# Causal mask by TensorE, keys in turns of four heads, and a later bias product in a two-layer transformer kernel

### What does this kernel compute?

```python
# second self attention: 16 heads of 8
wei = einsum('bhtf,bhsf->bhts', q, k) * 128 ** -0.5
wei = softmax(where(tril, wei, -inf), axis=-1)
attn = einsum('bhts,bhsf->bhtf', wei, v)
y = x + layernorm(attn, ln1_g, ln1_b)
# second MoE: 8 experts, top 2
h = relu(einsum('nd,edf->enf', flat, W1) + b1[:, None, :])
eo = einsum('enf,efd->end', h, W2) + b2[:, None, :]
moe = einsum('ne,end->nd', combine, eo)
out = y + layernorm(moe, ln2_g, ln2_b)
```

### What was edited?

The causal mask is added in PSUM: an identity times the mask opens the accumulation of each score chunk, and VectorE reads the masked scores directly. The second self attention's keys are made in groups of four heads, in turn on ScalarE and VectorE, and the scores of a chunk wait for that chunk's keys alone. In the second MoE the transposes of the gate weights and the bias product move to its last step, and `tc_` starts from zero. The down products of expert e wait, in both MoEs, for one addition less.

```diff
@@ tiles
+        ident_r = sb("ident_r", [128, 128], f32r)
+        causal_r = sb("causal_r", [128, SEQ], f32r)
@@ ScalarE (VectorE's heads_of_keys alike, with heads_of_keys(1, 1, 1) and (1, 1, 3))
-                for j in range(4 if call == 0 else 8):
-                    dst, m = (Kblk[:, :, (4 * c + j) * SEQ:(4 * c + j + 1) * SEQ], heads4[:, j:j + 1]) if call == 0 \
-                        else (Kblk[:, :, j * SEQ:(j + 1) * SEQ], heads16[:, j:j + 1])
+                for j in range(4):
+                    h = 4 * c + j
+                    dst, m = Kblk[:, :, h * SEQ:(h + 1) * SEQ], (heads4[:, j:j + 1] if call == 0 else heads16[:, h:h + 1])
...
                     heads_of_keys(1, 0, 0)
+                    heads_of_keys(1, 0, 2)
...
+            sc.activation(ident_r[:, :], ident[:, :], ACT.Identity).then_inc(causal_rounded, 1)
+            sc.activation(causal_r[:, :], mask_causal[:, :], ACT.Identity).then_inc(causal_rounded, 1)
             move_fm([(xn[:, :], "L0_ffn_ln1_g", "L0_ffn_ln1_b")])
@@ VectorE, self attention, shift(p)
-                        later = mask_causal[0:ROWS120, :].unsqueeze(1).broadcast_to([ROWS120, HEADS, SEQ])
-                        v.tensor_tensor(dst, x, by_bank(later), ALU.add).then_inc(s_read, 1)
-                        v.wait_ge(s_read, p + 1)
-                        seq(v.tensor_reduce(neg, keys_of(p, call), AX.X, ALU.max, negate=True))
-                        v.tensor_tensor(keys_of(p, call), keys_of(p, call),
-                                        neg.unsqueeze(2).broadcast_to([ROWS120, HEADS, SEQ]), ALU.add).then_inc(shifted, 1)
+                    seq(v.tensor_reduce(by_bank(neg.unsqueeze(2)), x, AX.X, ALU.max, negate=True))
+                    v.tensor_tensor(dst, x, by_bank(neg.unsqueeze(2).broadcast_to([ROWS120, HEADS, SEQ])), ALU.add) \
+                        .then_inc(shifted, 1)
@@ VectorE, second MoE
+            v.memset(tc_[:, :, :], 0.0).then_inc(dn_added, 1)
             gate(1)
-            v.wait_ge(combT_ps, 1)
-            seq(v.tensor_copy(combT[:, :], PS[0:EXPERTS, 7, 0:TOK]))
-            v.engine_nop().then_inc(combT_ready, 1)
-            v.wait_ge(proj_ps, proj.up())
-            v.tensor_copy(tc_[:, :, :], PS[0:TP, 0, :].rearrange("p (t c) -> p t c", t=TILES)).then_inc(dn_added, 1)
...
+                if not has_next:
+                    v.wait_ge(combT_ps, 1)
+                    v.tensor_copy(combT[:, :], PS[0:EXPERTS, 7, 0:TOK]).then_inc(combT_ready, 1)
                 if not isinstance(e, int) or e:
                     add_expert(e - 1, 1 - par, 1)

             static_and_loop(v, expert1, EXPERTS - 1)
+            v.wait_ge(dn_added, 2 * EXPERTS + 1)
+            v.wait_ge(proj_ps, proj.up())
+            tt(tc_[:, :, :], tc_[:, :, :], PS[0:TP, 0, :].rearrange("p (t c) -> p t c", t=TILES), ALU.add)
             add_expert(EXPERTS - 1, 1, 1)
@@ TensorE, self attention
+                        if p == 0 and call == 1:
+                            pe.wait_ge(qkv_act, 9 + c)
+                            pe.wait_ge(qkv_dve, 6 + c)
+                        if p >= 2 and c == 0:
+                            pe.wait_ge(shifted, first + p - 1)
...
+                        if call == 1:
+                            if p == 0 and c == 0:
+                                pe.wait_ge(causal_rounded, 2)
+                            pe.matmul(PS[0:ROWS120, bank, 0:n].rearrange("p (h k) -> p h k", k=SEQ),
+                                      ident_r[0:ROWS120, 0:ROWS120],
+                                      causal_r[0:ROWS120, :].unsqueeze(1).broadcast_to([ROWS120, HEADS // 2, SEQ]),
+                                      start=True, stop=False)
                         for b in (2 * p, 2 * p + 1):
...
-                                            Kblk[:, b, c * n:(c + 1) * n], start=True, stop=True)
+                                            Kblk[:, b, c * n:(c + 1) * n], start=call == 0, stop=True)
...
                     project_values(1, 0)
-                    scores(0)
-                scores(1)
+                    for c in range(2):
+                        scores(0, (c,))
+                        scores(1, (c,))
@@ TensorE, MoE
-                        pe.wait_ge(dn_added, e + EXPERTS * call + call + 1)
+                        pe.wait_ge(dn_added, e + EXPERTS * call + call)
...
                     up(e, par)
-                    if not isinstance(e, int) or e:
-                        down(e - 1, 1 - par)
-                    if call == 1 and isinstance(e, int) and e == 0:
-
+                    if call == 1 and not has_next:
                         pe.wait_ge(comb_ready, 2)
                         for t in range(TILES):
                             mm = pe.transpose(PS[0:EXPERTS, 7, t * TP:(t + 1) * TP], comb[:, :, t],
                                               ident[0:TP, 0:TP])
                         mm.then_inc(combT_ps, 1)
+                    if not isinstance(e, int) or e:
+                        down(e - 1, 1 - par)
+                    if call == 1 and not has_next:
                         pe.wait_ge(combT_ready, 1)
                         project_once(lambda t: combT[:, t * TP:(t + 1) * TP], b2[:, :], C)
```

More of the change, by code:

```diff
@@ L257, in build_program @@
         pads_zeroed = sem("pads_zeroed")
+        causal_rounded = sem("causal_rounded")
         s_ps = sem("s_ps")
-        s_read = sem("s_read")
         shifted = sem("shifted")
@@ L1011, in heads_of_keys @@
                 v.wait_ge(qkv_ps, (2, 6)[c // 2] if call == 0 else 15)
-                for j in range(4 if call == 0 else 8):
-                    dst, m = (Kblk[:, :, (4 * c + j) * SEQ:(4 * c + j + 1) * SEQ], heads4[:, j:j + 1]) if call == 0 \
-                        else (Kblk[:, :, (8 + j) * SEQ:(9 + j) * SEQ], heads16[:, 8 + j:9 + j])
+                for j in range(4):
+                    h = 4 * c + j
+                    dst, m = Kblk[:, :, h * SEQ:(h + 1) * SEQ], (heads4[:, j:j + 1] if call == 0 else heads16[:, h:h + 1])
                     ins = v.tensor_scalar(dst, PS[:, bank, 0:TOK].rearrange("p (b k) -> p b k", b=BATCH), m, None, ALU.mult)
@@ L1029, in projections @@
                     v.tensor_copy(big1[:, 0, :], PS[:, 2, 0:TOK]).then_inc(qkv_dve, 1)
-                    heads_of_keys(1, 1, 0)
+                    heads_of_keys(1, 1, 1)
+                    heads_of_keys(1, 1, 3)
             def self_attention(call, between=lambda p: None):
@@ L1040, in shift @@
                     neg = rneg[0:ROWS120, p % 2, :]
[L1041 to L1049, removed]
-                        v.wait_ge(pads_zeroed, 2)
-                        later = mask_causal[0:ROWS120, :].unsqueeze(1).broadcast_to([ROWS120, HEADS, SEQ])
-                        v.tensor_tensor(dst, x, by_bank(later), ALU.add).then_inc(s_read, 1)
-                        v.wait_ge(s_read, p + 1)
-                        seq(v.tensor_reduce(neg, keys_of(p, call), AX.X, ALU.max, negate=True))
-                        v.tensor_tensor(keys_of(p, call), keys_of(p, call),
-                                        neg.unsqueeze(2).broadcast_to([ROWS120, HEADS, SEQ]), ALU.add).then_inc(shifted, 1)
+                    if p >= 2 and call == 0:
+                        v.wait_ge(masked, p - 1)
+                    elif p >= 2:
+                        v.wait_ge(pt_ps, 2 * (first + p - 1))
+                    elif call == 1:
+                        v.wait_ge(pads_zeroed, 2)
+                    seq(v.tensor_reduce(by_bank(neg.unsqueeze(2)), x, AX.X, ALU.max, negate=True))
+                    v.tensor_tensor(dst, x, by_bank(neg.unsqueeze(2).broadcast_to([ROWS120, HEADS, SEQ])), ALU.add) \
+                        .then_inc(shifted, 1)
                 def sums(p):
@@ L1464, in self_attention, with scores @@
                 first = TILES * call
[L1466 to L1474, removed]
-                    n = 224 if call == 0 else HALF
-                    for c in range(4 if call == 0 else 2):
+                def scores(p, chunks):
+                    n = 224 if call == 0 else HALF
+                    for c in chunks:
+                        if p == 0 and call == 0 and c == 0:
+                            pe.wait_ge(qkv_act, 4)
+                            pe.wait_ge(qkv_dve, 4)
+                        if p == 0 and call == 1:
[3 more added lines that the diff above has]
+                            pe.wait_ge(shifted, first + p - 1)
+                        bank = softmax_banks(p) + (c // 2 if call == 0 else c)
+                        o = c % 2 * n if call == 0 else 0
+                        if call == 1:
[5 more added lines that the diff above has]
+                                      start=True, stop=False)
@@ L1477, in scores @@
                         for b in (2 * p, 2 * p + 1):
                             rows_ = slice(64 * (b % 2), 64 * (b % 2) + (64 if b % 2 == 0 else SEQ))
-                            bank = softmax_banks(p) + (c // 2 if call == 0 else c)
```

(20 more changed lines are left out.)

### Where does the old version spend its time?

One profiled execution on the slowest core, in us unless ns is written; L12 is line 12 of the kernel. 1 busy time (PEld: TensorE's weight loads), 2 busy tenths in 40 slices (PEclk: granted clock), 3 DMA queues, 4 the chain that ended last, 5 costly groups with the idle time before them and its releaser, 6 DMA issues.

```text
span 816.6 us, 12525 instructions
## 1 busy us (share of the span) xinstructions
PE 713.9 (87%) x4712; PEld 453.3 (56%) x4712; DVE 458.7 (56%) x1140; ACT 334.3 (41%) x496; POOL 287.0 (35%) x196
## 2 busy tenths in 40 slices
PE   1867679999999997879998999999999996667993
PEld 0555335555555553448996565565555553355883
DVE  6695946556765532466554665655666412667124
ACT  1622255554545553314222754544444442231340
POOL 4224053211222000201321668778787782001110
PEclk9966865999999999799999989999999998987998
DMA  6400200000000000210223000110010001000120
GB/s 197 150 2 1 62 1 0 1 13 13 13 1 14 13 13 12 85 45 34 83 75 79 0 22 20 32 32 12 23 31 13 13 13 51 1 1 26 52 77 12
DMA packets 23987, 27.31 MB, mean 33 GB/s; under 512 B 8957, under 2 KB 15589, under 8 KB 23933
## 3 DMA queue, kind: packets, MB, share of 16 engines
q1 hardware_dynamic: 23933, 26.59, 10.8%
HBM read 26.13 MB, written 0.28 MB: 32 GB/s over the span
## 4 chain that ended last, share of the span: by engine, by line
PE 68%; DVE 21%; DMA 4%; issue 2%; ACT 2%; SPq 1%; POOL 1%; DVEq 0%; ACTq 0%
PE PS L1678 17%; PE PS L1658 16%; PE PS L1628 9%; PE PS L1816 7%; PE PS L1801 7%; DMA craw<-in_ctx 4%; DVE mx L1126 4%; PE PS L1418 3%; DVE outs L1151 2%; PE PS L1410 2%; DVE cst L1249 2%; PE PS L1690 1%; PE PS L1595 1%; PE PS L1400 1%; PE PS L1773 1%
## 5 line engine op out<-in xcount | busy, mean ns | idle before, releaser
L1126 DVE TENSOR_REDUCE mx<-PS 128x1 f32<-128x500 f32 (+2 forms) x352 | 212.2, 649 | 112.4 <-PE PS L1628 111.1
L827 ACT ACTIVATE P<-PS 125x896 f32<-125x896 f32 x192 | 171.1, 918 | 177.9 <-PE PS L1658 163.9
L1628 PE MATMUL PS<-Kh,Qh 64*128 64x500 f32 (+1 forms) x448 | 129.6, 387 | 5.5 <-DVE mx L1126 2.5
L625 POOL TENSOR_TENSOR sums<-sums,P 125x896 f32<-125x896 f32 x48 | 101.3, 2109 | 36.7 <-ACT P L827 34.8
L1628 PEld LDWEIGHTS PS<-Kh,Qh 64*128 64x128 f32 x448 | 70.2, 195 | 77.9 <-issue 41.6
L655 POOL TENSOR_TENSOR wl<-we,wh 128x1024 fp32r<-128x1024 f32 (+1 forms) x16 | 30.0, 1882 | 214.9 <-DVE wh L1221 214.9
L1658 PE MATMUL PS<-Ql,Kh 64*125 64x448 f32 x384 | 99.9, 404 | 0.0
L604 POOL TENSOR_TENSOR Kl<-Y,Kh 128x750 fp32r<-128x750 f32 x16 | 29.1, 1824 | 159.8 <-ACT Y L806 119.2
L1658 PE MATMUL PS<-Qh,Kh 64*125 64x448 f32 x384 | 83.5, 372 | 0.0
L1678 PE MATMUL PS<-P,craw 125*64 125x448 f32 x384 | 82.8, 552 | 0.0
L1678 PE MATMUL PS<-P,XX 125*64 125x448 f32 x384 | 82.5, 551 | 0.0
(11 more groups left out here) (229 smaller groups left out, 973.2 us busy)
## 6 DMA issues: line engine op xcount, KB each, us to landing
we<-in_W SPq DMA_DIRECT2D x16, 256.0 KB, 2.7
rden<-inverses SPq DMA_DIRECT2D x28, 112.0 KB, 2.7
craw<-in_ctx SPq DMA_DIRECT2D x1, 3000.0 KB
Y<-in_ctxT SPq DMA_DIRECT2D x8, 375.0 KB, 3.1
we<-in_gp SPq DMA_DIRECT2D x8, 256.0 KB, 2.8
we<-in_up SPq DMA_DIRECT2D x8, 256.0 KB, 3.3
we<-in_dp SPq DMA_DIRECT2D x8, 256.0 KB, 2.6
wA<-in_a_li SPq DMA_DIRECT2D x3, 256.0 KB, 6.0
```

Of the source, the lines that this page charges most:

```text
L625: pool.tensor_tensor(sums[:, m % 2], sums[:, m % 2], P[:, 1, :, t, :], ALU.add).then_inc(pair_added, 1)
L827: sc.activation(P[:, n % 2, h2, :, :], PS[0:KP, 2 * h2:2 * h2 + 2, 0:HALF], ACT.Exp, scale=scale) \
L1126: v.tensor_reduce(dst, src, AX.X, ALU.max).then_inc(max_read[t], 1)
L1628: ins = pe.matmul(PS[:, max_bank(b, m, t), k * n:(k + 1) * n], q[:, r * 128:(r + 1) * 128], Kh[64 * t:64 * t + 64, b % 3, o:o + n], start= ...
```

### What were the times without the change?

| | us |
|---|---|
| median of 3 runs | 822.62 |
| lowest, highest | 817.22, 823.28 |
| profiled execution, its own time | 818.36 |
| its span in the trace | 816.6 |
| PE busy in the span | 713.9 |
| DVE busy | 458.7 |
| ACT busy | 334.3 |
| POOL busy | 287.0 |

### What was expected?

TensorE and VectorE were taken to alternate with little slack in three places; 3.2 + 2.1 - 0.3 + 2.7 = 7.7 us gained, less 0.6 us, gave 815.5 us from 822.62, range 810.5 to 820.5.

### Did it help?

The edit saved 1.1% of the run time.

| | before | after |
|---|---|---|
| median, us | 822.29 (4 runs) | 811.93 (4 runs) |
| lowest, highest | 817.22, 823.28 | 810.34, 813.23 |
| profiled execution, its own time | 818.36 | 813.23 |
| its span | 816.6 | 811.5 |

The ratio is 0.9887, 95% interval 0.9849 to 0.9924: 1.1% faster, 10.4 us by the medians. The two profiled executions differ by only 5.1 us: the one of before was among the fastest of its kernel, the one of after the slowest of its own. So the two traces can't be the whole account. The outcome, faster by more than 1%, is the one to which the prediction gave 0.40; it held a change within 1% for likelier (0.56).

What follows compares the result with a forecast made beforehand.

Steps and rivals of the forecast that it cites:

- the attention's sum: Second self attention: earlier first reduction 0.7 us plus mask passes removed 3.3 us, less 0.8 us of mask products: 3.2 us gained.
- an earlier first pass: Second self attention: with half the keys' heads ready about 2.1 us early, the first reduction starts some 0.7 us earlier.
- three mask passes: Second self attention: VectorE's 1.10 us mask pass leaves the chain of waits for pairs 0, 2 and 3: 3.3 us gained.
- 0.6 us taken off: Second MoE: deducted from the total gain because TensorE may do its second up products at half clock for longer.
- the way to a slower kernel of 825 us: Attention and MoE: half clock throughout attention, mask products 0.4 us each, earlier MoE start at half clock; slower by over 1%: 0.04.
- A mask product: Second self attention, TensorE: about 0.2 us each, like an up product at full clock; pairs 2 and 3 pay 0.4 us each.
- the moved bias product: Second MoE: 3.36 us between first and second up products saved, about 1.3 us paid at the end: 2.1 us gained.
- the relaxed wait: Both MoEs: last down product no longer waits for the previous expert's addition; 2.7 us gained, 1.35 us in each.
- the new memset: Second MoE: it delays the gate and so the first relu, about 0.3 us lost.

### Why was the prediction right, and where it was not?

The prediction was 815.5 us, 810.5 to 820.5; the kernel took 811.93 us against 822.29. Direction and range held, the time near the lower end of the range, with 10.4 us gained where 7.1 were forecast. The split between the parts did not hold, and that the range did owes something to luck: the part that was taken for the smaller gave the most.

**The main cause** is the self attention, and in it that VectorE no longer makes a pass for the causal mask. With the attention's edits alone the kernel took 815.07 us against 822.39, 7.3 us less where the whole change gives 10.4; the prediction gave the attention 3.2. VectorE's mask pass is the part that counts: the keys' new order alone changed nothing (821.37 against 821.04 us), adding the mask products while VectorE still masked made it 823.01 us, and leaving out both the pass and the products gave 816.75 us.

**The term that was mis-sized** is the attention's sum, 0.7 us for an earlier first pass, 3.3 for three mask passes, less 0.8 for mask products, 3.2 us in all: it took the clock of one trace as given. The trace of before was one of the fastest executions of its kernel (818.36 us, median 822), with the attention's main stretch at 24.5 us and a clock of 0.85. In three other profiled kernels in which VectorE masks, the same stretch took 28.4 to 29.7 us at 0.62 to 0.79; in the five in which it doesn't, 21.4 to 23.6 us at 0.85 to 1.00. That difference is larger than three passes of 1.12 us. In these traces the clock was low for longer in this stretch where VectorE's turn between TensorE's pieces is three passes (3.3 us) than where it is two (2.2 us). The prediction had the clock only as a loss (0.6 us taken off, and the way to a slower kernel of 825 us), not as a gain.

How much of the gain goes with the clock can be estimated from executions of the unchanged kernel before, where 0.01 of span clock goes with 4.1 us on one chip and 5.0 us on the other. The attention's edits alone raised the mean clock from 0.9185 to 0.929, which by the line of its own chip stands for about 4.1 us of the 7.3; 3.2 us are left, against 2.4 us by the measured terms below. The MoE edits alone went with a lower mean clock, 0.915, which stands for 1.5 us lost beside the 3.5 us gained.

That removing the pass gives the time is shown. That more comes of it than the pass's own length is shown only where the mask products take its place (7.3 us, at least 6.1). With no mask at all the gain was 4.3 us at a mean clock of 0.920, against 0.917 of before; three passes (3.3 us) and a first pass that came 1.2 us earlier in its trace make that up by themselves. So the way by which the clock comes in, TensorE's shorter waits, is the reading that fits and not an isolated fact, and why the kernel with the products gained more clock than the one without stays open.

**Terms of the attention's sum.** The first pass over scores was to start 0.7 us earlier; it did so by 0.6 us (7.27 to 6.65 us, counted from the end of the key projection). Three passes of 1.1 us did leave the chain. A mask product was taken at 0.2 us, as an up product costs; it costs 0.37 to 0.4, and pairs 2 and 3 pay 0.74 us each instead of 0.4. By these terms the sum is 0.6 + 3.3 - 1.5 = 2.4 us. With every mask product issued twice, the second costs 0.21 us: the product itself was sized rightly, what it costs to put it between the key products, which use the array in two column groups, was left out.

**The MoEs.** 4.5 us were predicted (2.1 for the moved bias product, 2.7 for the relaxed wait, less 0.3 for the new memset) and 3.5 measured with their edits alone (818.86 against 822.39, 1.7 to 4.7 us by the interval), so the size was right, but not for the reasons given. In the two traces moving the bias product gives more than the 2.1 us: from the first up product until the first down product 12.8 us became 7.4, since besides the 3.4 us gap the second up products ran at full clock (3.3 us at 1.00) where they had run at half (4.8 us at 0.53); the end pays 1.4 us. But the trace of before is the longest of six with the early bias product (11.3 to 12.8 us; the three with the late one take 7.4 to 8.0), and with the bias product alone put back the kernel took 814.53 us against 811.93, 2.6 us that are not clear of 2.1. The 0.6 us taken off, as the second up products might run at half clock for longer, had the wrong sign: in the trace of after it was the first ones that did (0.60), at no cost to the stage. The new memset took 0.48 us, but the first relu started 1.3 us after the first up product in both traces, so the 0.3 us term was nothing. The relaxed wait removed both stalls of 1.37 us, as predicted, but with it alone on top of the attention edits the medians are only 0.5 us apart (814.53 against 815.07 us, six executions each, so up to about 2 us may be hidden): the key projection, 260 us later and untouched, ran mostly at half clock in all four traces that have the relaxed wait (3.9 us, mean clock 0.61 to 0.62) and at full clock in four of five without (2.5 us; the fifth took 4.8 us at 0.50).

Two errors thus met: the attention too small by 4 us, the MoEs too large by 1. They cancel in small part only; with the 0.6 us taken off as well, the forecast was 3.3 us short of the 10.4.

The Trainium skill, "TensorE: Matmul & The Clock Gate", Part 1 (What's actually happening), says that the window by which the clock is decided runs freely, so that one kernel has more or fewer slow products from run to run. The executions here agree: those of one unchanged kernel spread from 816.35 to 825.0 us, at span clocks of 0.912 to 0.927. That the key projection met half clock in all four traces with the relaxed wait, and in one of five without, may mean that the phase is not wholly free against the kernel's own time; nine traces are few for that, and no run tests it.

### What carries over to other kernels?

Where TensorE works in short pieces between another engine's turns, one trace shows one draw of its clock; look at the spread of times and clocks over executions before taking its stages as the kernel's. Shortening the other engine's turn there can give more than its own length: three passes of 1.1 us gave 7.3 us in one kernel, though in another, with no mask at all, 4.3 us. A gap closed upstream may be paid back by a later stage that now meets the clock's change, as 1.5 of 2.7 us seem to have been here. A full-width product put between column-grouped products cost its own 0.2 us and about as much again.

### What was not expected of the hardware?

- An up product of 448 columns takes 0.2 us at full clock; a mask product of 448 columns ahead of column-grouped key products takes 0.4, and a second one right behind it 0.21.
- In one profiled execution each: with the mask products doubled the clock stayed full through all 21.8 us of the attention with TensorE busy for 16.6 of them; where VectorE masked and the products were issued and discarded, it was 0.79 over 28.4 us with 19.8 busy.
- More work on TensorE and, it seems, less time: the kernel with the attention's edits alone, the mask in products, took 815.07 us (0.9906 of before), the same with no mask at all 816.75 (0.9950 of before). They ran on two chips, and the intervals barely miss each other (0.9885 to 0.9926, 0.9927 to 0.9972).
